# The second batch's tiles turned by VectorE in 32x32 blocks and normalised by GpSimd

## The edit

For batch 1, GpSimd normalises each tile. VectorE turns it with 16 transposes, each of 32 partitions by eight blocks of 32 columns, written to the partitions of `xT` where the blocks belong. TensorE's transposes of batch 1 and ScalarE's copies of them are gone. Batch 0 is as it was.

```diff
@@ vector_program
-        def normalise(i):
-            j = i % 4
-            slot = j % 2
-            e.wait_ge(x_full[slot], loads_before(i, True))
-            e.wait_ge(stat_done[1], i // 4 + 1)
-            e.wait_ge(tb_full[i % 2], tb_use(1, i - 2) if i >= 2 else tb_use(0, 14 + i))
-            e.tensor_scalar(out=xntok[i % 2][:, :], in0=slots[slot], scalar1=nr[1][:, i:i + 1],
-                            scalar2=biasn[1][:, i:i + 1], op0=MUL, op1=ADD).then_inc(xn_full[1], 1)
+        def turned(i):
+            src = xntok[i % 2][:, :].rearrange("p (c f) -> p c f", c=8)
+            dst = slot_of(1, i // 4)[:, :].rearrange("p (c f) -> p c f", c=8)
+            e.wait_ge(xn_full[1], i + 1)
+            for m in range(4):
+                for n in range(4):
+                    at = (i % 4) * 128 + 32 * m
+                    ins = e.transpose(out=dst[32 * n:32 * n + 32, :, at:at + 32],
+                                      in_=src[32 * m:32 * m + 32, :, 32 * n:32 * n + 32])
+            ins.then_inc(xt_done, 1)
@@ the loop over t
                     column_math(t)
-                    normalise(4 * t)
-                    normalise(4 * t + 1)
+                    turned(4 * t)
                 e.wait_ge(q_full[0], 4 * b + t + 1)
                 e.tensor_copy(qT[:, 0:512], qbank[0][:, :]).then_inc(qc_done[0], 1)
+                if b == 0:
+                    turned(4 * t + 1)
                 for q in range(4):
                     soft_out(b, t, q)
                 if b == 0:
-                    normalise(4 * t + 2)
-                    normalise(4 * t + 3)
-                for i in range(4 * t, 4 * t + 4):
-                    out_tile(b, i)
+                    turned(4 * t + 2)
+                out_tile(b, 4 * t)
+                out_tile(b, 4 * t + 1)
+                if b == 0:
+                    turned(4 * t + 3)
+                out_tile(b, 4 * t + 2)
+                out_tile(b, 4 * t + 3)
@@ tensor_program: sims, out_group
-                e.wait_ge(tb_free[i % 2], tb_use(b, i))
+                if b == 0:
+                    e.wait_ge(tb_free[i % 2], tb_use(i))
+                else:
+                    e.wait_ge(xt_done, i + 1)
...
-            if b == 0:
-                transposes(1, 4 * t)
-                transposes(1, 4 * t + 1)
...
-                    if b == 0 and h == 0:
-                        transposes(1, i)
@@ scalar_program
                 if b == 0:
-                    for i in range(4 * t, 4 * t + 4):
-                        transposed(1, i)
                     r_copy(1, t)
@@ gpsimd_program
+        def normalise(i):
+            e.wait_ge(x_full[i % 2], loads_before(i, True))
+            e.wait_ge(stat_done[1], i // 4 + 1)
+            if i < 2:
+                e.wait_ge(tb_full[i % 2], tb_use(14 + i))
+            else:
+                e.wait_ge(xt_done, i - 1)
+            e.tensor_scalar(out=xntok[i % 2][:, :], in0=slots[i % 2], scalar1=nr[1][:, i:i + 1],
+                            scalar2=biasn[1][:, i:i + 1], op0=MUL, op1=ADD).then_inc(xn_full[1], 1)
+
         for n in range(31):
+            if n < 16 and n % 4 == 0:
+                for i in range(n, n + 4):
+                    normalise(i)
             if n + 2 < 32:
                 add_b2(n + 2)
```

More of the change, by code:

```diff
@@ L161, in build_program @@
     rb_copied = sem("rb_copied")
+    xt_done = sem("xt_done")
     xn_full = [sem(f"xn_full{i}") for i in range(2)]
@@ L191, in slot_of, with tb_use @@
         return xT[(4 * b + g) % 5]
-    def tb_use(b, i):
-        return 9 * b + i // 2 + 1
+    def tb_use(i):
+        return i // 2 + 1
     def freed_before(e, key):
@@ L212, in build_program, with loads_before @@
     b2bc, _ = bass.broadcast_tensor_aps(b2[0:1, :], b2b[:, :])
+    def loads_before(i, again):
+        g, j = i // 4, i % 4
+        return 16 * (2 + 4 * g + (2 if again else 0) + j // 2 + 1)
     def res_slot(n):
@@ L262, in tensor_program, with transposes @@
     def tensor_program(e):
-        def transposes(b, i):
+        def transposes(i):
             src, bank = xntok[i % 2], i % 2
-            e.wait_ge(xn_full[b], i + 1)
-            if tb_use(b, i) > 1:
-                e.wait_ge(tb_free[bank], tb_use(b, i) - 1)
+            e.wait_ge(xn_full[0], i + 1)
+            if tb_use(i) > 1:
+                e.wait_ge(tb_free[bank], tb_use(i) - 1)
             for dc in range(DC):
@@ L288, in sims @@
             if b == 0:
-                transposes(0, 0)
+                transposes(0)
             for i in range(16):
@@ L295, in sims @@
                     if i < 15:
-                        transposes(0, i + 1)
-                e.wait_ge(tb_free[i % 2], tb_use(b, i))
+                        transposes(i + 1)
+                if b == 0:
+                    e.wait_ge(tb_free[i % 2], tb_use(i))
+                else:
+                    e.wait_ge(xt_done, i + 1)
                 own, s_ = slot_of(b, g), i % 4
@@ L327, in spread @@
             else:
-                e.wait_ge(tb_free[k - 2], 9 * b + 8)
+                e.wait_ge(tb_free[k - 2], 8 + b)
             e.wait_ge(diag_done, 4 * b + k + 1)
@@ L570, in counters @@
             else:
-                e.wait_ge(tb_full[k - 2], 9 * b + 9)
+                e.wait_ge(tb_full[k - 2], 9 + b)
                 e.tensor_copy(part, tbank[k - 2][:, :]).then_inc(tb_free[k - 2], 1)
@@ L577, in soft_in @@
             else:
-                e.wait_ge(tb_free[t - 2], 9 * b + 9)
+                e.wait_ge(tb_free[t - 2], 9 + b)
             n = 4 * (4 * b + t) + q
@@ L593, in soft_out @@
             e.tensor_tensor(out=c, in0=c, in1=zb[q], op=MAX).then_inc(cf_done, 1)
-        def normalise(i):
-            j = i % 4
-            slot = j % 2
-            e.wait_ge(x_full[slot], loads_before(i, True))
-            e.wait_ge(stat_done[1], i // 4 + 1)
-            e.wait_ge(tb_full[i % 2], tb_use(1, i - 2) if i >= 2 else tb_use(0, 14 + i))
-            e.tensor_scalar(out=xntok[i % 2][:, :], in0=slots[slot], scalar1=nr[1][:, i:i + 1],
-                            scalar2=biasn[1][:, i:i + 1], op0=MUL, op1=ADD).then_inc(xn_full[1], 1)
-        def loads_before(i, again):
-            g, j = i // 4, i % 4
-            return 16 * (2 + 4 * g + (2 if again else 0) + j // 2 + 1)
+        def turned(i):
[8 more added lines that the diff above has]
+            ins.then_inc(xt_done, 1)
         def out_tile(b, i):
@@ L689, in vector_program, with transposed @@
                 if b == 0:
-                    normalise(4 * t + 2)
-                    normalise(4 * t + 3)
-                for i in range(4 * t, 4 * t + 4):
-                    out_tile(b, i)
+                    turned(4 * t + 2)
[5 more added lines that the diff above has]
+                out_tile(b, 4 * t + 3)
     def scalar_program(e):
-        def transposed(b, i):
+        def transposed(i):
             bank, s_ = i % 2, i % 4
-            e.wait_ge(tb_full[bank], tb_use(b, i))
-            dst = slot_of(b, i // 4)[:, :].rearrange("p (c f) -> p c f", c=8)
+            e.wait_ge(tb_full[bank], tb_use(i))
+            dst = slot_of(0, i // 4)[:, :].rearrange("p (c f) -> p c f", c=8)
             e.copy(dst[:, :, s_ * 128:(s_ + 1) * 128],
@@ L716, in normalise @@
             if i >= 2:
-                e.wait_ge(tb_full[i % 2], tb_use(0, i - 2))
+                e.wait_ge(tb_full[i % 2], tb_use(i - 2))
             e.activation(out=xntok[i % 2][:, :], in_=slots[i % 12], func=AFT.Identity,
@@ L762, in scalar_program @@
         inv_root(2)
-        transposed(0, 0)
+        transposed(0)
         normalise(2)
         inv_root(3)
-        transposed(0, 1)
+        transposed(1)
         normalise(3)
         r_root(0)
-        transposed(0, 2)
+        transposed(2)
         inv_root(4)
         normalise(4)
-        transposed(0, 3)
+        transposed(3)
         inv_root(5)
@@ L775, in scalar_program @@
         normalise(5)
-        transposed(0, 4)
+        transposed(4)
         r_root(1)
@@ L779, in scalar_program @@
         below(0, 2)
-        transposed(0, 5)
+        transposed(5)
         inv_root(6)
@@ L786, in scalar_program @@
         r_root(2)
-        transposed(0, 6)
+        transposed(6)
         normalise(7)
@@ L790, in scalar_program @@
         r_copy(0, 2)
-        transposed(0, 7)
+        transposed(7)
         inv_root(7)
@@ L794, in scalar_program @@
         below(0, 6)
-        transposed(0, 8)
+        transposed(8)
         normalise(9)
@@ L798, in scalar_program @@
         r_root(3)
-        transposed(0, 9)
+        transposed(9)
         inv_root(8)
@@ L802, in scalar_program @@
         below(0, 8)
-        transposed(0, 10)
+        transposed(10)
         r_copy(0, 3)
@@ L806, in scalar_program @@
         below(0, 9)
-        transposed(0, 11)
+        transposed(11)
         inv_root(9)
@@ L810, in scalar_program @@
         below(0, 10)
-        transposed(0, 12)
+        transposed(12)
         normalise(13)
         below(0, 11)
-        transposed(0, 13)
```

(5 more changed lines are left out.)

## The program it belongs to

```python
xn = layernorm(x)
normed = xn * rsqrt(max(sum(xn * xn), 1e-12))
counter = sum(relu(normed @ normed.T), axis=-1)          # 2048 x 2048 similarities
counter = softplus(counter[:, None] @ W1 + b1)           # 2048 x 1024
attn = concat([xn, counter], axis=-1) @ W2               # W2: 2048 x 1024
ffn = (gelu((xn @ U1) @ V1 + fb1) @ U2) @ V2 + b2        # rank 256, d_ff 4096
out = x + attn + ffn
```

## The kernel as it stood

| | |
|---|---|
| median of 3 runs | 679.37 us |
| profiled execution, its own time | 676.59 us |
| span of its slowest core | 675.0 us |
| PE busy | 649.4 us (96%) |
| DVE busy | 306.8 us (45%) |
| ACT busy | 374.7 us (56%) |
| POOL busy | 191.8 us (28%) |
| chain that ended last | PE 91%, DVE 4%, issue 2%, ACT 1%, DMA 1% |

### One profiled run, no edit

The page is one execution under the profiler, slowest core; times in us unless marked ns, Lnnn a source line. Parts: engine busy times, 40 slices in busy tenths (PEclk is TensorE's granted clock), DMA queues, the critical chain, the costliest instruction groups (busy, mean ns, idle before and its releaser), DMA issues.

```text
span 675.0 us, 10555 instructions; the slowest of 8 cores (672.0 to 675.0 us)
## 1 busy us (share of the span) xinstructions
PE 649.4 (96%) x3280; PEld 309.2 (46%) x3280; DVE 306.8 (45%) x665; ACT 374.7 (56%) x515; POOL 191.8 (28%) x190
## 2 busy tenths in 40 slices
PE   3878998999999999999999999999999999999997
PEld 2534543444444444444445544444444444444443
DVE  5846366733574285437434434721361325126031
ACT  5776641884488177537822344388157617815750
POOL 2368881002400420240034667100240051034011
PEclk9989997999999999999999999999999999999999
DMA  8899992222551444155324000000240051024002
GB/s 260 274 144 137 183 240 47 93 95 93 178 166 65 156 156 148 72 186 161 122 97 153 2 1 1 0 1 1 94 155 1 1 201 49 0 94 156 1 18 108
DMA packets 25270, 69.43 MB, mean 103 GB/s; under 512 B 2688, under 2 KB 7808, under 8 KB 25216
## 3 DMA queue, kind: packets, MB, share of 16 engines
q1 hardware_dynamic: 12384, 43.02, 19.6%
q0 software_dynamic: 12688, 25.69, 15.7%
q10 hardware_dynamic: 144, 0.03, 0.0%
HBM read 61.40 MB, written 16.78 MB: 116 GB/s over the span
## 4 chain that ended last, share of the span: by engine, by line
PE 91%; DVE 4%; issue 2%; ACT 1%; DMA 1%; POOL 0%; DVEq 0%; SPq 0%; ACTq 0%; POOLq 0%
PE s L394 16%; PE s L339 16%; PE s L380 16%; PE q L347 16%; PE s L306 15%; PE s L387 4%; PE s L318 3%; PE tb L269 2%; DMA stage<-x 1%; DVE cf L561 1%; DVE bnout L473 1%; DVE bnout L474 1%; PE q L332 1%; ACT xntok L718 1%; PE tb L332 1%
## 5 line engine op out<-in xcount | busy, mean ns | idle before, releaser
L838 ACT ACTIVATE hb<-s,fb1c 128x512 bf16<-128x512 f32 x256 | 172.4, 691 | 95.4 <-PE s L339 95.1
L339 PE MATMUL s<-pT,v1sb 128*128 128x512 bf16 x512 | 148.4, 379 | 0.0
L347 PE MATMUL q<-hb,u2sb 128*128 128x512 bf16 x512 | 148.4, 379 | 0.0
L306 PE MATMUL s<-xT 128*128 128x512 bf16 (+3 forms) x640 | 123.2, 353 | 0.9 <-ACT xT L700 0.9
L961 POOL DMA_DIRECT2D out<-stage x31 | 17.8, 573 | 369.7 <-DVE stage L614 369.3
L380 PE MATMUL s<-w2sb,xT 128*128 128x512 bf16 x512 | 117.0, 379 | 0.0
L394 PE MATMUL s<-w2sb,cf 128*128 128x512 bf16 x512 | 117.0, 379 | 0.0
L614 DVE TENSOR_TENSOR stage<-s,stage 128x512 f32<-128x512 f32 x64 | 42.0, 688 | 124.1 <-PE s L394 120.9
L953 POOL TENSOR_TENSOR stage<-stage,b2b 128x1024 f32<-128x1024 f32 x32 | 76.0, 2377 | 46.5 <-DMA stage<-x 46.2
L306 PEld LDWEIGHTS s<-xT 128*128 128x128 bf16 x640 | 60.6, 100 | 59.2 <-issue 3.5
L882 POOL TENSOR_TENSOR cf<-cf,scaled 128x512 f32<-128x512 f32 (+2 forms) x72 | 77.6, 1090 | 32.9 <-ACT scaled L736 31.6
(11 more groups left out here) (71 smaller groups left out, 451.8 us busy)
## 6 DMA issues: line engine op xcount, KB each, us to landing
stage<-x SPq DMA_DIRECT2D x80, 512.0 KB, 4.8
out<-stage POOLq DMA_DIRECT2D x31, 512.0 KB, 3.3
w2sb<-W POOLq DMA_DIRECT2D x8, 512.0 KB, 14.6
v1sb<-V POOLq DMA_DIRECT2D x4, 512.0 KB, 9.1
u2sb<-U POOLq DMA_DIRECT2D x4, 512.0 KB, 7.6
b2b<-b SPq DMA_DIRECT2D x1, 512.0 KB, 13.1
u1sb<-U POOLq DMA_DIRECT2D x1, 512.0 KB, 5.7
v2sb<-V POOLq DMA_DIRECT2D x1, 512.0 KB, 19.1
```

The costliest lines, as they stand in the source:

```text
L306: ins = e.matmul(sbank[bank][:, 0:w], own[:, dc * 512 + s_ * 128:dc * 512 + (s_ + 1) * 128], other[:, dc * 512:dc * 512 + w], start=(dc == ...
L339: ins = e.matmul(sbank[bank][:, :], v1sb[:, rc * 4096 + fc * 128:rc * 4096 + (fc + 1) * 128], pT[t][:, rc * 512:(rc + 1) * 512], start=(rc ...
L347: ins = e.matmul(qbank[rc][:, :], u2sb[:, fc * 256 + rc * 128:fc * 256 + (rc + 1) * 128], hbf[fc % 4][:, :], start=(fc == 0), stop=(fc == 31))
L838: e.activation(out=hbf[fc % 4][:, :], in_=sbank[bank][:, :], func=AFT.Gelu_apprx_tanh, bias=fb1c[:, fc:fc + 1]).then_inc(s_free[bank], 1)
```

## Forecast, written ahead of the run

TensorE was taken to bound the output groups of batch 0; each loses 5.7 us waiting for VectorE and regains 1.2 us of transposes, 4.5 us net, about 18 to 20 us in four: 699 us, range 683 to 722.

## Measured

Run time went up by 3.6%.

The changed kernel takes 704.62 us (median of 4 runs) against 679.64 us before (4 runs): 1.0361 times as long, 95% interval 1.0325 to 1.0397, or 25.0 us more by the medians and 24.5 us by the ratio. The profiled execution took 705.68 us, its slowest core 704.1 us. In some executions of these kernels one die, four of the eight cores, is granted a lower clock and the time is longer, as in one of the four here (770.28 us, clocks of 0.87 to 0.89); no ratio counts them.

A forecast was written before the change was run, and what follows sets the result against it.

The forecast's parts named there:

- TensorE bounds the stretch and loses transposes worth about 10 us: Four output groups of batch 0: TensorE, busy throughout, loses 128 transposes worth about 10 us, 2.5 us a group.
- 1.2 was forecast: Each output group, behind the opening of the fifth accumulation: half of the removed 2.5 us of transposes, 1.2 us, comes off.
- Each transpose takes an estimated 0.33 us, a tile 5.3 us: VectorE, 256 transposes of 256 columns: half a 512-column operation's 0.60 us plus some fixed cost, 0.33 us each, 5.3 us a tile.
- GpSimd's normalise takes about the 2.4 us of an addition of the same size: Start of each output group: VectorE must wait for GpSimd's normalise, sized by an equally large addition of 2.4 us.
- Order decides, not the sum: the path is 2.1 + 3T + 4.1, 22.1 us from the group's start to the fifth accumulation, against 16.4: VectorE's path before the first emptied bank: normalise wait, three turned tiles, copies and cf; each group loses 5.7 us there.
- T: VectorE's time to turn one tile, forecast at 5.3 us.
- The fourth tile costs nothing: Each output group: the fourth tile is turned while TensorE still has filled banks to make, so it costs 0.
- Sum of 18 to 20 us, 699 us: Four output groups: 4.5 us lost in each, about 18 to 20 us together; slower by over 0.5% had chance 0.80.
- a transpose of 0.45 us at some 40 us: VectorE's transposes, slower case: 0.45 us each makes a tile 7.2 us and adds some 40 us; no separate chance given.

## Afterwards

### Why the prediction was right, and which term was too small

The main cause of the 25.0 us: in every output group VectorE turns two tiles between its copy of `qT` and the first output bank that it empties. Each takes 7.2 us, and TensorE, which holds all four output banks, stands and waits: on the profiled core it opened its fifth accumulation 21.9 to 27.3 us after the group's start, against 16.4 before. With one VectorE copy in place of the 16 transposes of each of just these two tiles the kernel took 667.7 us instead of 704.6; with all four tiles so replaced, and GpSimd still normalising, it took 667.6 us. So with these two gone the first and the fourth tile, half of the work, cost nothing. The first tile still stands on the same path, but alone it fits into the 15.5 us that TensorE needs anyway for its first four accumulations.

- *TensorE bounds the stretch and loses transposes worth about 10 us.* Right in kind, the size too large. With no tile turned, the kernel was 11.4 us faster than before, but only 7.1 us of it are the transposes: each group got 1.8 us shorter (59.15 against 60.94), and not 2.5. Another 2.1 us come from a side effect that the prediction did not have: ahead of the first group one addition of GpSimd no longer runs beside VectorE's small operations, which took 9.2 us instead of 11.3. In the changed kernel the transposes' part ahead of the fifth accumulation is hidden under the waits; behind it a group got 0.9 us shorter, where 1.2 was forecast.
- *Each transpose takes an estimated 0.33 us, a tile 5.3 us.* This is the term that was mis-sized most. They took 0.436 us each and 7.18 us for a tile, 1.9 us more, three times in a group. The estimate took half the time of a 512-column operation, about 1.2 ns a column with a little fixed cost. Split into twice as many instructions, a tile took 8.15 us, which puts the fixed part at 0.06 us and the columns at 1.5 ns each, if it is linear. Why a column takes 1.5 ns was not tested. The page "Vector Engine (DVE) Microarchitecture Reference" of the Trainium skill, section 3.8, calls the 32x32 reorder array "Pipelined to sustain one element per cycle per lane"; at the 0.96 GHz that the page "VectorE: DVE Perf Modes" of the Trainium skill states under "Specifications", that is an estimated 0.27 us for 256 columns. The trace does not agree for this strided bfloat16 form: 0.436 us.
- *GpSimd's normalise takes about the 2.4 us of an addition of the same size.* Too much: 1.20 us when nothing else was in the way. It gave 1.2 us back.
- *Order decides, not the sum: the path is 2.1 + 3T + 4.1, 22.1 us from the group's start to the fifth accumulation, against 16.4.* Right in kind. It was 21.9 us in the first group of the profiled core and 26.0 to 27.3 in the others; that the first met 22.1 is chance. The formula with the measured 7.18 and 1.2 gives 26.6. The first group comes earlier since there VectorE was already turning 4.5 us ahead of the group's start.
- *The fourth tile costs nothing.* Right: with it replaced by a copy the kernel took 705.3 us, with it turned 704.6.
- *Sum of 18 to 20 us, 699 us.* Measured 25.0 and 704.6, inside the range of 683 to 722, but partly by luck, as errors offset each other. With the measured 7.18 for T alone the forecast's own sum is 40.6 us, and the prediction itself put a transpose of 0.45 us at some 40 us. The shorter normalise takes off 4.8 us, the gain behind the fifth accumulation was 1.2 us less in the four groups together, and the first group lost 4.7 us less than the formula says. That leaves 32.3 us, as the profiled core shows. Its first group began 2.5 us earlier than that of the core profiled before, which gives 29.7, and on the mean of the eight cores, where the waits were shorter, the loss was 25.9.

What the forecast's sum did not say is that the waits hide each other. Replacing the second tile alone saved 9.4 us, replacing the second and third 36.9. With the second gone, ScalarE's softplus and the third tile become the end of the same path. Part of the small 9.4 is the clock: the fifth accumulations opened 16.0 us earlier together, and slower matmuls behind them took 6.9 us of it back (means of eight cores). Moving second, third and fourth tile behind output tiles, with all work kept, made it worse, about 725 us: the bank came early, but `qT` of the next group and the last output tiles came late, and 14 of the 20 us were lost behind the groups, where the second batch's similarities began while VectorE was still turning the last tile. VectorE was busy only some 55 of 70 us in a group (25.4 in the 27 us from 207 to 234, 29.7 in the 43 us from 234 to 277), yet in neither order did its chain, with the waits for loads, for GpSimd and for TensorE, fit four more tiles into the 60.9 us that a group took before. Whether another order of GpSimd's work would make room was not tested.

TensorE's granted clock was 0.76 to 0.84 in the 11 us behind each wait for `cf`, between the levels of 2.4 and 1.2 GHz, and 1.0 there before the change. In the profiled core this cost nothing of its own at that place: the 32 matmuls took 8.75, 9.19, 8.52 and 9.38 us in the four groups instead of 7.07, and each time the fifth accumulation opened 10.5 us after the first of them, when VectorE had emptied the bank. It did cost on two other cores, where the stretch behind the first group's fifth accumulation took 18.8 to 18.9 us instead of 16.0, and with the second tile replaced, where the eight matmuls behind a wait of 5.4 us took 3.57 us instead of 1.89.

### What to carry to other kernels

Moving work from a full engine to one that is 45% busy pays only where the receiving engine has a gap at that point of its program: write down what it still has to do before the full engine's next release, and add the moved time there. Then close the loop: work pushed behind that release can come back in the next round, or behind the last one, if the receiver's serial chain, waits included, is longer than the round. Remove moved pieces singly and in pairs when testing, since one of two serial delays hides the other and a wait can lower the clock of what follows: here 9.4 us for one and 36.9 us for both.

### What the runs showed of the hardware

A VectorE transpose of 32 partitions by 256 columns in bfloat16 took 0.436 us, and one of 128 columns 0.277 us; back to back they come every 0.449 and 0.255 us. A VectorE operation can wait for GpSimd in full. Ahead of the first output group, VectorE's small products of 128x128 took 2.42 to 2.43 us each where GpSimd's additions ran back to back beside them, three in the kernel before and two in the changed one, and 0.34 us behind them. In the kernel with no tile turned, the same copy of 128x1024 bfloat16 took 0.42 us alone and 2.73 us where it began 0.08 us ahead of GpSimd's addition as the two timelines give it, and ended with it; first the row of GpSimd, then two of VectorE:

```profile
219.01 2.36 POOL L960 TENSOR_TENSOR stage<-stage,b2b 128x1024 f32<-128x1024 f32 x1
```

```profile
213.38 0.42 DVE L604 COPY xT<-xntok 128x1024 bf16<-128x1024 bf16 x1
...
218.93 2.73 DVE L604 COPY xT<-xntok 128x1024 bf16<-128x1024 bf16 x1
```

The page "SBUF — State Buffer" of the Trainium skill, section "SBUF: two separate sides", states that VectorE and GpSimd share a port pair as an exclusive lock, which a VectorE operation in a 2-port mode, or with two inputs in SBUF against a GpSimd operation that reads SBUF, and the GpSimd operation hold for a whole instruction, whichever starts first. The trace agrees on the waiting, as the copy ends at 221.66 and the addition at 221.37. It does not bear out who waits: by the recorded starts the copy was first, by 0.08 us, and yet it waited. The transposes showed nothing of the kind, with 7.17 to 7.19 us a tile whether GpSimd was at work beside them for none of that time or for 4.3 us of it.
